# Expert weights of the second feed-forward addressed through a TensorE register

**Profiler page.** One profiled execution on the slowest core, in us unless ns is written; L12 is line 12 of the kernel. 1 busy time (PEld: TensorE's weight loads), 2 busy tenths in 40 slices (PEclk: granted clock), 3 DMA queues, 4 the chain that ended last, 5 costly groups with the idle time before them and its releaser, 6 DMA issues.

```text
span 569.1 us, 13780 instructions
## 1 busy us (share of the span) xinstructions
PE 532.5 (94%) x4032; PEld 497.8 (87%) x4032; DVE 428.6 (75%) x1402; ACT 289.9 (51%) x882; POOL 169.0 (30%) x184
## 2 busy tenths in 40 slices
PE   2999999999999978799799998988999999999997
PEld 2999999999898867588678877768999999999997
DVE  5967767767977767989998998864776776777673
ACT  4544444444446474666476675333444444444443
POOL 5621222000110215369558659850000000000000
PEclk9999999999999988899999999986999999999999
DMA  8800000000000000000000000000000000000000
GB/s 257 263 2 2 1 0 1 0 0 0 1 2 1 1 1 1 0 2 2 0 2 1 1 2 2 1 0 2 11 10 12 18 9 9 18 9 9 11 20 20
DMA packets 11578, 10.01 MB, mean 18 GB/s; under 512 B 2192, under 2 KB 11536, under 8 KB 11536
## 3 DMA queue, kind: packets, MB, share of 16 engines
q1 hardware_dynamic: 11104, 9.35, 5.2%
q10 hardware_dynamic: 432, 0.14, 0.1%
HBM read 7.38 MB, written 2.10 MB: 17 GB/s over the span
## 4 chain that ended last, share of the span: by engine, by line
PE 78%; DVE 13%; issue 4%; ACT 2%; DMA 1%; SPq 1%; DVEq 1%; ACTq 0%
PE bank L1125 21%; PE bank L1127 20%; PE bank L1126 20%; PE bank L1154 5%; PE bank L1322 4%; DVE M L963 3%; PE bank L1337 1%; PE bank L1313 1%; PE bank L1135 1%; DVE dtq L888 1%; DVE gxn L852 1%; DVE bc L933 1%; PE bank L1306 1%; DMA x<-u_dram 1%; DVE xc L933 1%
## 5 line engine op out<-in xcount | busy, mean ns | idle before, releaser
L458 ACT ACTIVATE M<-bank,prob 128x128 f32<-128x128 f32 x256 | 94.2, 368 | 153.1 <-PE bank L1127 136.3
L1125 PE MATMUL bank<-w1h,turned_hi 128*128 128x256 f32 (+1 forms) x576 | 168.2, 292 | 2.3 <-DVE w1l L711 2.3
L1127 PE MATMUL bank<-w1h,turned_lo 128*128 128x256 f32 (+1 forms) x576 | 164.6, 286 | 0.0
L1126 PE MATMUL bank<-w1l,turned_hi 128*128 128x256 f32 (+1 forms) x576 | 162.7, 282 | 0.0
L746 DVE SCALAR_TENSOR_TENSOR M<-bank,prob,M 128x128 f32<-128x128 f32 x256 | 89.4, 349 | 75.8 <-ACT M L458 74.3
L1125 PEld LDWEIGHTS bank<-w1h,turned_hi 128*128 128x128 f32 x576 | 110.7, 192 | 4.1 <-DVE turned_lo L733 2.2
L1126 PEld LDWEIGHTS bank<-w1l,turned_hi 128*128 128x128 f32 x576 | 110.7, 192 | 0.2
L1127 PEld LDWEIGHTS bank<-w1h,turned_lo 128*128 128x128 f32 x576 | 110.3, 191 | 0.0
L1125 PE MATMUL bank<-w2h,turned_hi 128*128 128x256 f32 x288 | 105.2, 365 | 2.1 <-DVE turned_lo L751 2.0
L305 POOL TENSOR_TENSOR rstd<-ve,half_neg 128x1 f32<-128x1 f32 x32 | 18.0, 563 | 262.2 <-DVE ve L721 262.2
L1154 PE MATMUL bank<-ident,M 128*128 128x128 f32 x288 | 78.8, 274 | 4.3 <-DVE turned_lo L751 2.4
(11 more groups left out here) (155 smaller groups left out, 1007.6 us busy)
## 6 DMA issues: line engine op xcount, KB each, us to landing
out_dram<-x SPq DMA_DIRECT2D x16, 128.0 KB, 1.7
x<-u_dram SPq DMA_DIRECT2D x3, 512.0 KB, 5.5
xc<-wg_up_dram SPq DMA_DIRECT2D x4, 256.0 KB, 4.5
zs<-wg_up_dram SPq DMA_DIRECT2D x4, 256.0 KB, 5.0
xc<-w_in_t_dram SPq DMA_DIRECT2D x3, 264.0 KB, 6.7
xc<-w_down_dram SPq DMA_DIRECT2D x4, 128.0 KB, 4.9
zs<-w_down_dram SPq DMA_DIRECT2D x4, 128.0 KB, 5.4
x<-u_dram SPq DMA_DIRECT2D x1, 384.0 KB, 4.5
```

Of the source, the lines that this page charges most:

```text
L458: act.activation(sil[:, r % 3, :], bank[1 + r % 3][:, 0:I], ACT.Silu, scale=prob[:, s, e:e + 1]).then_inc(F.silu, 1)
L1125: pe.matmul(out_ap, lhs[0], rhs[0], start=first, stop=False)
L1126: pe.matmul(out_ap, lhs[0], rhs[1], start=False, stop=False)
L1127: return pe.matmul(out_ap, lhs[1], rhs[0], start=False, stop=last)
```

**Timings so far.**

| | before |
|---|---|
| time, median of 2 runs | 576.45 us (575.48 to 577.42) |
| span of the profiled execution, first to last instruction | 569.1 us |
| TensorE busy, matmuls | 532.5 us, 94% |
| VectorE busy | 428.6 us, 75% |
| ScalarE busy | 289.9 us, 51% |
| GpSimd busy | 169.0 us, 30% |
| mean granted TensorE clock | 0.977 |

**Task.**

```python
def _L0_ffn_ref(hidden_states, router_w, gate_up_w, down_w, shared_gate_w, shared_up_w, shared_down_w):
    ...
    shared = jax.nn.silu(x @ shared_gate_w) * (x @ shared_up_w) @ shared_down_w
    logits = x @ router_w
    top_val, top_idx = jax.lax.top_k(logits, K)                  # K = 2, 8 experts
    probs = jnp.zeros_like(logits).at[...].set(jax.nn.sigmoid(top_val))
    xin = probs.T[:, :, None] * x[None]
    gu = jnp.einsum('etd,edf->etf', xin, gate_up_w)              # (8, 256, 256)
    gate, up = jnp.split(gu, 2, axis=-1)
    h = jax.nn.silu(gate) * up
    expert_out = jnp.einsum('eti,eid->etd', h, down_w)           # (8, 128, 256)
    combined = shared + expert_out.sum(axis=0)

x = x + 0.5 * ffn(layernorm(x))
x = x + mixer(layernorm(x))
x = x + 0.5 * ffn(layernorm(x))     # the one that the change touches
```

**Patch.** GpSimd writes the numbers 0 to 7 into a new tile of one partition. In the second feed-forward, each gate and up product and each down product of an expert (not of the shared one) is preceded on TensorE by a load of the expert's number from that tile into a register. The matmuls' moving operand (the weights) is then addressed by an offset computed from the register, where before it was a constant of the program. The weights read, the products and their order are the same. The register loads stand ahead of the semaphore waits of the product. There are 16 x 8 x 2 = 256 of them in one execution.

```diff
--- before.py
+++ after.py
@@ -99,6 +99,7 @@
         upto = sb("upto", [P, P])
         iota8 = sb("iota8", [P, E])
         half_neg = sb("half_neg", [P, G])
+        which = sb("which", [1, E], mybir.dt.int32)
         cw, cb = sb("cw", [P, NC, TAPS]), sb("cb", [P, NC])
         nw = sb("nw", [P, KI])
         bias8, alog8, a8, d8 = sb("bias8", [P, H]), sb("alog8", [P, H]), sb("a8", [P, H]), sb("d8", [P, H])
@@ -163,6 +164,7 @@
         late_split = sem("late_split")
         const_done = sem("const_done")
         a8_done = sem("a8_done")
+        which_done = sem("which_done")
         stored = sem("stored")
 
         def family(prefix, names):
@@ -298,6 +300,7 @@
                                pattern=[[1, P]], channel_multiplier=-1).then_inc(const_done, 1)
             pool.iota(iota8[:], pattern=[[1, E]], base=0, channel_multiplier=0,
                       allow_small_or_imprecise_dtypes=True).then_inc(const_done, 1)
+            pool.iota(which[:], pattern=[[1, E]], base=0, channel_multiplier=0).then_inc(which_done, 1)
 
             def root(F, t, s):
 
@@ -1136,15 +1139,19 @@
                 ins.then_inc(F.xT, 1)
 
             def gate_up(F, q, r, t, s, e):
+                c0, n = (0, CG + E) if e == SH else (CG + E + e * CG, CG)
+                cols = slice(c0, c0 + n)
+                if F is FFN[1] and e != SH:
+                    of = pe.value_load(which[0:1, e:e + 1], min_val=0, max_val=E - 1)
+                    cols = bass.ds(of * CG + CG + E, CG)
                 if not isinstance(q, int) or q >= 3:
                     pe.wait_ge(F.hidden, count(q - 3))
                 pe.wait_ge(F.xlo, t + 1)
                 if F is FFN[0] and isinstance(t, int) and t == 0:
                     pe.wait_ge(w1_lo, e + 2)
-                c0, n = (0, CG + E) if e == SH else (CG + E + e * CG, CG)
                 for k in range(KD):
                     ins = product(bank[1 + r % 3][:, 0:n], (xTh[:, s, k, :], xTl[:, s, k, :]),
-                                  (w1h[:, k, c0:c0 + n], w1l[:, k, c0:c0 + n]), k == 0, k == KD - 1)
+                                  (w1h[:, k, cols], w1l[:, k, cols]), k == 0, k == KD - 1)
                 ins.then_inc(F.gate_up, 1)
 
             def h_turn(F, q, r):
@@ -1155,6 +1162,10 @@
 
             def down(F, q, r, s, e, t):
 
+                w = (w2h[:, e + 1, :], w2l[:, e + 1, :])
+                if F is FFN[1] and e != SH:
+                    of = pe.value_load(which[0:1, e:e + 1], min_val=0, max_val=E - 1)
+                    w = tuple(a[:].rearrange("p e d -> p (e d)")[:, bass.ds(of * D + D, D)] for a in (w2h, w2l))
                 if F is FFN[0] and isinstance(t, int) and t == 0:
                     pe.wait_ge(w2_split, 2 * (e + 2))
                 pe.wait_ge(F.hlo, count(q))
@@ -1162,8 +1173,7 @@
                     pe.wait_ge(F.added, t - 1)
                 if F is FFN[1] and e == SH and isinstance(t, int) and t == 1:
                     pe.wait_ge(S.added, T)
-                product(bank[5 + s][:, 0:D], (hTh[:, r % 3, :], hTl[:, r % 3, :]),
-                        (w2h[:, e + 1, :], w2l[:, e + 1, :]), e == SH, e == E - 1).then_inc(F.down, 1)
+                product(bank[5 + s][:, 0:D], (hTh[:, r % 3, :], hTl[:, r % 3, :]), w, e == SH, e == E - 1).then_inc(F.down, 1)
 
             def ffn(F, beside):
                 def tile(t, s):
@@ -1370,6 +1380,7 @@
                     o_mm(T - 1)
 
             pe.wait_ge(const_done, 8)
+            pe.wait_ge(which_done, 1)
             x_turn(FFN[0], 0, 0)
             gate_up(FFN[0], 0, 0, 0, 0, SH)
             h_turn(FFN[0], 0, 0)
```

**After the run.** The edit cost 24.5% of the run time.

The changed kernel takes 713.48 us (median of two runs, 710.89 to 716.07) where the kernel before takes 576.45 us. The ratio is 1.245, with a 95% interval of 1.236 to 1.255. That is 137.0 us more, or 137.0 / 256 = 0.535 us for each register load. Where a ratio is given with its interval, it leaves out executions that were slowed at a lower granted clock, while the medians are over all executions.

What follows compares the result with a forecast made beforehand. The prediction took TensorE to bound the kernel where the change acts, and added 256 loads x 0.33 us = 84 us to 576 us, giving 660 us, with a range of 584 to 790 us.

Steps and rivals of the forecast that it cites:

- TensorE paces the stage, and the other engines have slack: Second feed-forward: TensorE busy 165.83 of the last 169.00 us; VectorE and ScalarE, 117.71 and 79.55 us busy, don't matter.
- A load costs as much as a restart of TensorE after a gap: Matmul behind each register load, if not fed until the register is there: 0.14 + 0.30 - 0.11 = 0.33 us a load.
- an assumed 0.7 us a load: Larger cost per load, with SBUF round trip and several register operations a product, which 0.33 us omits: 755 us.
- The 0.33 us taken as a fixed addition to the array's time: Second feed-forward: the loads' hold-up comes straight out of TensorE, 256 x 0.33 = 84 us on top of 576 us.
- The gaps may lower the clock: Gaps on TensorE may lower its clock, 0.93 in a stretch with 91.91 of 100 us busy; no time given.
- The other side: TensorE's sequencer runs far enough ahead that loads and arithmetic hide behind queued matmuls: about 578 us; within 2%, chance 0.15.

**Why the prediction was right, and which term of it was too small.**

The main cause of the 137 us is that TensorE's sequencer, the part that reads the program and hands matmuls to the array, became the bottleneck of the second feed-forward. A step of ten matmuls takes the array 1.18 us. The sequencer needs 2.35 us for the step's instructions since the change. Of these, 2 x 0.646 = 1.29 us are the two register loads with their bounds checks (0.360 us the load, 0.209 and 0.077 us the check), and 3 x 0.246 = 0.74 us are the computations of three addresses. Two kernels show it from two sides. With the loads replaced by one register move each and the register addresses kept, the kernel took 579.5 us, not to be told from the kernel before (576.4 us beside it). With the loads kept and two of ten matmuls of a step left out, it took 716.8 us, no less than the changed kernel's 713.5 us (710.9 to 716.1), and a tile of tokens took 20.0 us in both.

Point by point:

- **TensorE paces the stage, and the other engines have slack.** Right. ScalarE and VectorE went on waiting for TensorE. In the changed kernel ScalarE's SiLU waited 206.0 us in all for the matmuls from 400 us to the end, where it had waited 68.3 us.
- **A load costs as much as a restart of TensorE after a gap: 0.14 us of issue and a first matmul of 0.30 us in place of 0.11, so 0.33 us, 256 x 0.33 = 84 us in all, 660 us.** This is the term that was mis-sized: it measured 137.0 / 256 = 0.535 us a load, 713.5 us, inside the range of 584 to 790 us. The 0.33 us were the restart of an array that had run dry, worked out from the end of the kernel. Here the gap is not a restart. Its length is the sequencer's time for load, bounds check and address arithmetic, less the work that the array still has queued. The first matmul behind a gap does add 0.38 us where one in the stream adds 0.12, but the sequencer goes on meanwhile to its next load, so this is no cost of its own. The prediction named the round trip to SBUF and several register operations as what the 0.33 us left out, and these are what the step's 2.35 us consist of. It had no row to price them, so its upper end came from an assumed 0.7 us a load: that the measured time fell inside the range is owed to the width of the range, in part to luck, and not to the sum.
- **The 0.33 us taken as a fixed addition to the array's time.** That picture is wrong, though the direction came out right. The two times don't add; the longer one counts. Loads with their bounds checks alone cost 52 us (625.4 us against 573.2 us), address arithmetic with one register move a product cost about 4 us by the trace (less than the spread of the times), and loads and arithmetic together cost 137 us. The first 1.18 us of sequencer time in a step lie under the array's work, and everything beyond lies open. This is also why leaving out matmuls worth 30 us of array time brought nothing.
- **The gaps may lower the clock.** They did not in the changed kernel: the granted clock was 0.99 of 2.4 GHz from 400 us to the end. In the kernel with two of ten matmuls left out it was 0.86 between 420 and 700 us, at no cost in time, since the array wasn't the bottleneck.
- **The other side, given a chance of 0.15 within 2%: the sequencer runs ahead far enough to hide the loads, 578 us.** It did not come about. The lead exists, and once a tile it is enough: in the shared expert's step, where seven matmuls with constant addresses come before a load, the next product started without a gap. But a lead can only build up where the sequencer needs less time than the array, and with 2.35 against 1.18 us a step it never does. Asking for half of the loads seven matmuls earlier brought nothing (720.0 us), because the load holds the sequencer in order rather than making a later instruction wait.

The branch at the loop's end is a small case of the same. The kernel before has a branch of 0.21 us at each turn of TensorE's loop and no gap of the array there. In the changed kernel four gaps of 0.98 to 0.99 us, the longest of the stage, stand where the loop turns, since the branch and the register work beside it come on top of the load (start in us, us added):

```profile
511.53 0.12 PE bank L1130
511.65 0.98 issue
512.63 0.38 PE bank L1128
```

Shown by runs: that the cost is sequencer time, that address arithmetic without the loads is hidden but for about 4 us, and that it is no latency that an earlier request would hide. Only read from traces is how 0.646 us split between load and check. One run supports the split: without the check, and with one move a product more, the kernel took 665.0 us, 48 us less than the changed kernel where 256 x (0.286 - 0.087) = 51 us follow from the split. Not tried is a kernel that keeps all eight numbers in registers for the whole stage.

**What to carry to other kernels.**

An engine with matmuls back to back has two times to add up: the array's, and the sequencer's, which the busy share doesn't count. Before putting register work into such a stage, sum the sequencer's instructions of a step at their distance from start to start (here 0.36 us a load, 0.29 us its bounds check, 0.25 us the two operations of an address with the matmuls they feed, 0.09 us a move). As long as the sum stays below the array's time they cost next to nothing here, and above it every further one was paid in full. It follows, though no run here tried it, that a value should be loaded once for as many products as can share it; and look in the trace for what a bounds check adds to it.

**What the runs showed of the hardware.**

- A load of one int32 from SBUF into a register of TensorE was recorded with 0.302 us and held the sequencer for 0.360 us, in order, even where nothing needed the value soon. The Trainium skill, page "DMA: Bandwidth & Descriptors", section "Latency and other measured facts", gives a floor of about 600 ns for a `tensor_load`. The trace here has half of that, and the measurement decides.
- The bounds check that came with the load took almost as long as the load: one fused register operation of 0.151 us and an assertion of 0.018 us, 0.286 us from start to start, against 0.055 us recorded for a fused operation that computes an address.
- Matmuls cost the sequencer almost nothing. In each step the last two matmuls of the gate and up product lie in the program between two ALU operations whose starts were 0.112 us apart, and with one of these two matmuls left out the distance was 0.113 us. Leaving out two of ten matmuls of a step left the time of a tile at 20.0 us.
- In the changed kernel a taken branch of TensorE's two loops was recorded with 0.215 to 0.231 us, the last one of each loop, not taken, with 0.083 us.
